# Order of units, turns and value products, and the split of the row maxima, in a styled attention kernel

**Profile.** The page is one execution under the profiler, slowest core; times in us unless marked ns, Lnnn a source line. Parts: engine busy times, 40 slices in busy tenths (PEclk is TensorE's granted clock), DMA queues, the critical chain, the costliest instruction groups (busy, mean ns, idle before and its releaser), DMA issues.

```text
span 467.9 us, 9274 instructions
## 1 busy us (share of the span) xinstructions
PE 428.1 (91%) x3570; PEld 218.1 (47%) x3570; DVE 357.6 (76%) x601; ACT 330.6 (71%) x664; POOL 79.7 (17%) x141
## 2 busy tenths in 40 slices
PE   4879989999999999999999999999999999999887
PEld 3635544444444444444444444444444443334345
DVE  6568897888878788889888888888887879991024
ACT  2321457798878777878789887878787778888660
POOL 6305180000602000002020203021212112000000
PEclk9998997999999999999999999999999999999899
DMA  7427916120437230303334414011030320000013
GB/s 209 129 50 279 190 43 251 35 48 9 141 125 241 105 80 10 74 8 71 148 71 162 100 23 107 19 43 41 16 91 15 94 85 25 4 13 3 18 46 101
DMA packets 22257, 38.85 MB, mean 83 GB/s; under 512 B 5546, under 2 KB 14250, under 8 KB 22214
## 3 DMA queue, kind: packets, MB, share of 16 engines
q1 hardware_dynamic: 20342, 36.95, 28.3%
q10 hardware_dynamic: 1872, 1.31, 1.1%
HBM read 19.92 MB, written 14.93 MB: 74 GB/s over the span
## 4 chain that ended last, share of the span: by engine, by line
PE 68%; DVE 10%; ACT 6%; issue 5%; DMA 4%; POOL 3%; SPq 2%; ACTq 0%; POOLq 0%
PE ps L909 22%; PE ps L859 14%; PE ps L879 14%; PE ps L787 13%; DVE mx L573 7%; ACT prob L726 3%; PE ps L918 3%; ACT ob L669 2%; DMA Wr<-in_L_cond_q_weight_dram 2%; SPq L300 1%; DMA den<-denominators 1%; DMA qst<-mT 1%; PE ps L782 1%; DMA denominators<-ob 1%; PE ps L852 1%
## 5 line engine op out<-in xcount | busy, mean ns | idle before, releaser
L573 DVE TENSOR_REDUCE mx<-ps 128x1 f32<-128x512 f32 x512 | 322.3, 684 | 61.0 <-PE ps L879 58.3
L726 ACT ACTIVATE prob<-ps 128x512 f32<-128x512 f32 x512 | 274.3, 604 | 64.0 <-PE ps L859 59.9
L879 PE MATMUL ps<-kst,qst 48*128 48x512 f32 x512 | 165.0, 445 | 6.5 <-DVE mx L573 4.8
L859 PE MATMUL ps<-qst,kst 51*128 51x512 f32 x512 | 167.0, 461 | 1.2 <-DMA qst<-mT 1.0
L909 PE MATMUL ps<-prob,vv 128*32 128x256 f32 x2048 | 141.5, 389 | 12.7 <-ACT ob L669 10.9
L879 PEld LDWEIGHTS ps<-kst,qst 48*128 48x128 f32 x512 | 74.6, 187 | 60.6 <-DVE mx L573 46.7
L859 PEld LDWEIGHTS ps<-qst,kst 51*128 51x128 f32 x512 | 71.9, 186 | 55.1 <-ACT prob L726 49.1
L909 PEld LDWEIGHTS ps<-prob,vv 128*32 128x32 f32 x2048 | 53.5, 109 | 74.9 <-ACT prob L726 24.4
L457 POOL TENSOR_TENSOR mpc<-nm,zeros 128x16 bf16<-128x16 f32 x16 | 3.5, 220 | 215.8 <-DVE nm L579 215.8
L787 PE MATMUL ps<-xT,WT 128*128 128x256 f32 (+1 forms) x112 | 34.5, 433 | 0.6 <-DVE xT L551 0.4
L787 PEld LDWEIGHTS ps<-xT,WT 128*128 128x128 f32 x112 | 19.1, 189 | 12.9 <-issue 10.3
(11 more groups left out here) (73 smaller groups left out, 225.2 us busy)
## 6 DMA issues: line engine op xcount, KB each, us to landing
qst<-q_pieces SPq DMA_DIRECT2D x30, 192.0 KB, 3.6
kst<-k_pieces SPq DMA_DIRECT2D x30, 192.0 KB, 4.4
q_pieces<-hi SPq DMA_DIRECT2D x4, 1024.0 KB, 4.1
k_pieces<-hi SPq DMA_DIRECT2D x4, 1024.0 KB, 4.9
X<-in_x_dram SPq DMA_DIRECT2D x4, 512.0 KB, 8.1
q_pieces<-lo SPq DMA_DIRECT2D x4, 512.0 KB, 5.0
k_pieces<-lo SPq DMA_DIRECT2D x4, 512.0 KB, 6.7
X<-in_x_dram SPq DMA_DIRECT2D x2, 1024.0 KB, 8.2
```

The lines of the kernel that those rows point to most:

```text
L573: nc.vector.tensor_reduce(mx[:, p % 2, 2 * r + hd:2 * r + hd + 1], ps[:, q % MAX_BANKS], AX.X, ALU.max).then_inc(chunk_taken, 1)
L726: last = nc.scalar.activation(prob[:, v % 4, c, hd], ps[:, bank], ACT.Exp, scale=SCALE)
L859: last = nc.tensor.matmul(ps[:, bank], kst[rows(hd, ROWS), p % SLOTS, s * P:(s + 1) * P].bitcast(F32R), qst[rows(hd, ROWS), p % SLOTS, c * ...
L879: nc.tensor.matmul(ps[:, q % MAX_BANKS], qst[rows(hd, HEAD_ROWS), p % SLOTS, qt * P:(qt + 1) * P].bitcast(F32R), kst[rows(hd, HEAD_ROWS), ...
```

**Timings so far.**

| | before |
|---|---|
| time, median of 3 runs | 471.84 us |
| the profiled execution's own time | 470.01 us |
| its span in the profile | 467.9 us |
| TensorE (PE) busy | 428.1 us, 91% |
| VectorE (DVE) busy | 357.6 us, 76% |
| ScalarE (ACT) busy | 330.6 us, 71% |
| GpSimd (POOL) busy | 79.7 us, 17% |
| granted clock of TensorE, mean | 0.985 |

**Computes.**

```python
# B=2, S=1024, H=256, 16 heads of d=16; s1, s2 = halves of cond
dc = lambda w, s: rsqrt(einsum('oi,bi->bo', w**2, s**2) + 1e-8)      # for q, k, v (s1), w, u (s2)
xn = layernorm(x * s1[:, None, :], eps=1e-5)
q, k = heads((xn @ Wq.T) * dc(Wq, s1)), heads((xn @ Wk.T) * dc(Wk, s1))
v_flat = (xn @ Wv.T) * dc(Wv, s1) * s2
attn = softmax(q @ k.T * d**-0.5)                                    # 1024 x 1024 for each of 32 (b, head)
o = (attn @ heads(v_flat)).reshape(B, S, H)
out = x + (o @ Ww.T) * dc(Ww, s2) + (v_flat @ Wu.T) * dc(Wu, s2)
```

**Change tried.** The negated maxima are split in two float32 pieces by VectorE, right behind their reduction, where GpSimd made three bfloat16 pieces in five operations. The turn is a float32 one. The period's unit stands first, the turn behind it, and in periods with a unit the products with the values of two steps back come later. The units for the turned weights (`wu`, `m`) move from late in the order to its start; what they need (styles, squares, demodulation) moves into the lead, and the normalisation of the second batch (`stats`, `roots`, `norm_apply`) moves out of the lead into the first steps.

```diff
-HEAD_ROWS, MAX_ROWS = 48, 3
+HEAD_ROWS, MAX_ROWS = 48, 2
...
-        mpc = sb("mpc", [P, 2, 2, MAX_ROWS, TB], BF16)
+        mpc = sb("mpc", [P, 2, 2, MAX_ROWS, TB], F32)
...
-        SQUARES_STEP = 10
-
-        rest = [("xt", t) for t in range(TB // 2, TB)] + [("qk", 2, m, n) for m in (Q, K) for n in range(2 * C)]
+        NORM_STEP = STEPS
+
+        rest = [("wu", i, b) for b in range(B) for i in range(2)] + [("m", b, o) for b in range(B) for o in range(HH)]
+        rest += [("xt", t) for t in range(TB // 2, TB)] + [("qk", 2, m, n) for m in (Q, K) for n in range(2 * C)]
         rest += [("v", t) for t in range(TB, NT)] + [("qk", 3, m, n) for m in (Q, K) for n in range(2 * C)]
-        rest += [("wu", i, b) for b in range(B) for i in range(2)] + [("m", b, o) for b in range(B) for o in range(HH)]
-        rest += [("skip", t) for t in range(TB)]
-        rest += [("att", t) for t in range(TB)]
-        beside = {1 + 2 * n: unit for n, unit in enumerate(rest)}
+        rest += [("skip", t) for t in range(TB)] + [("att", t) for t in range(TB)]
+        beside = {2 + 2 * n: unit for n, unit in enumerate(rest)}
...
@@ gpsimd
+            for n in range(4):
+                style(n, W + n // B, n % B)
             style_tokens(2)
             style_tokens(3)
-            for k in (2, 3):
-                inverse_roots(k)
-                shift(k)
+            demodulate_rest()
...
-            def split_max(p):
...
-                nc.gpsimd.tensor_tensor(piece[2], rem[:, 1], zero, ALU.add).then_inc(negmax_split, 1)
...
+            events += [(1.7, "roots", 2), (3.7, "roots", 3)]
...
@@ vector
+            def split_max(p, q):
+
+                i = p % 2
+                dve.wait_ge(chunk_taken, q + 1)
+                nc.vector.tensor_reduce(nm[:, i].rearrange("p h (f q) -> p h f q", f=2),
+                                        mx[:, i].rearrange("p (f k q h) -> p h f q k", f=2, k=C, h=2),
+                                        AX.X, ALU.max, negate=True).then_inc(negmax_ready, 1)
+                dve.wait_ge(negmax_ready, p + 1)
+                if p >= 2:
+                    dve.wait_ge(bank_filled, index[("turn", p - 2)] + 1)
+                nc.vector.tensor_scalar(mpc[:, i, :, HI].bitcast(I32), nm[:, i].bitcast(I32), 12, 12,
+                                        ALU.logical_shift_right, ALU.logical_shift_left).then_inc(msplit_own, 1)
+                dve.wait_ge(msplit_own, p + 1)
+                nc.vector.tensor_tensor(mpc[:, i, :, LO], nm[:, i], mpc[:, i, :, HI], ALU.subtract).then_inc(negmax_split, 1)
...
-            events += [(block_step(6) + 0.1, "stats", 2), (block_step(8) + 0.1, "stats", 3)]
+            events += [(1.1, "stats", 2), (3.1, "stats", 3)]
...
@@ scalar
-            def norm_apply(k):
-                act.wait_ge(drop_ready, k - B + 1)
-                for t in range(k * TB // 2, (k + 1) * TB // 2):
-                    nc.scalar.activation(X[:, t], X[:, t], ACT.Identity, scale=rstd[:, t:t + 1],
-                                         bias=drop[:, t:t + 1]).then_inc(xhat_ready, 1)
-
+            def norm_apply(t):
+                act.wait_ge(drop_ready, 2 * t // TB - 1)
+                nc.scalar.activation(X[:, t], X[:, t], ACT.Identity, scale=rstd[:, t:t + 1],
+                                     bias=drop[:, t:t + 1]).then_inc(xhat_ready, 1)
+
+            SQUARES_AT = index[("qk", 1, Q, 1)]
...
-                if unit == ("qk", 1, Q, 3):
-                    norm_apply(2)
-                if unit == ("qk", 1, K, 1):
-                    norm_apply(3)
...
+                if SQUARES_AT <= n < SQUARES_AT + 4:
+                    i = n - SQUARES_AT
                     squares(i, W + i // B, i % B)
+                if unit[0] == "st" and unit[2:] == (0, 0) and unit[1] in range(NORM_STEP, NORM_STEP + TB):
+                    norm_apply(TB + unit[1] - NORM_STEP)
...
@@ tensor
-                    last = nc.tensor.transpose(ps[0:2 * MAX_ROWS * TB, bank].bitcast(BF16)[:, 0:P],
-                                               mpc[:, p % 2].rearrange("p h c t -> p (h c t)"), identb[:])
+                    last = nc.tensor.transpose(ps[0:2 * MAX_ROWS * TB, bank, 0:P],
+                                               mpc[:, p % 2].rearrange("p h c t -> p (h c t)"), identf[:])
...
             for a in range(0, LAG, 2):
                 b = a + 1
                 q = 2 * (BLOCKS + LEAD) + 4 * a
+                if a in beside:
+                    fill(index[beside[a]])
                 if a % STEPS == TURN_AT and a // STEPS + 1 < PAIRS:
-                    fill(index[("st", a, 0, 0)] - 1)
-                scores(a, 0)
-                if b in beside:
+                    fill(index[("turn", a // STEPS + 1)])
+                if a in beside:
+                    next_chunks(q, 1)
+                    scores(a, 0)
+                    scores(a, 1)
+                    next_chunks(q + 1, 2)
+                    scores(a, 2)
                     values_of(a - 2, (0, 1))
-                    scores(a, 1)
-                    scores(a, 2)
-                    next_chunks(q, 2)
-                    fill(index[beside[b]])
-                    next_chunks(q + 2, 1)
                     scores(a, 3)
+                    next_chunks(q + 3, 1)
                     scores(b, 0)
-                    next_chunks(q + 3, 2)
+                    next_chunks(q + 4, 2)
                     scores(b, 1)
                     values_of(a - 1, (0, 1))
                     scores(b, 2)
-                    next_chunks(q + 5, 1)
                     scores(b, 3)
                     next_chunks(q + 6, 2)
                 else:
+                    scores(a, 0)
                     values_of(a - 2, (0,))
...
```

More of the change, by code:

```diff
@@ L106, in cond_attention @@
         nm = sb("nm", [P, 2, 2, TB], F32)
-        nmr = sb("nmr", [P, 2, 2, 2, TB], F32)
-        mpc = sb("mpc", [P, 2, 2, MAX_ROWS, TB], BF16)
+        mpc = sb("mpc", [P, 2, 2, MAX_ROWS, TB], F32)
         mT = sb("mT", [2 * MAX_ROWS * TB, 2, P], F32)
@@ L168, in cond_attention @@
             p, s = divmod(v, STEPS)
+            if v in beside:
+                banked.append(beside[v])
             if s == TURN_AT and p + 1 < PAIRS and v < LAG:
                 banked.append(("turn", p + 1))
[L171 to L174, removed]
+            banked += [("st", v, c, hd) for c in range(C) for hd in range(2)]
             if s == TURN_AT and p + 1 < PAIRS and v >= LAG:
@@ L333, in _ @@
             events += [(block_step(0) + 0.1 * p, "stacks", p) for p in range(1, PG)]
-            events += [(STEPS * (p - 3) + 0.3, "stacks", p) for p in range(PG, PAIRS)]
+            events += [(max(STEPS * (p - 3) + 0.3, qk_step(p // PG, K) + 3.1), "stacks", p) for p in range(PG, PAIRS)]
             events += [(qk_step(g, m) + 3.0, "pieces", (g, m)) for g in range(1, G) for m in (Q, K)]
-            events += [(STEPS * 3 - 1.6, "x", b) for b in range(B)]
+            events += [(STEPS * 4 - 1.6, "x", b) for b in range(B)]
             events += [(STEPS * (p + 1) + 1.5, "output", p) for p in range(PAIRS - 1)]
@@ L409, in style @@
                                         ALU.mult).then_inc(styled, 1)
[L411 to L415, removed]
             def demodulate_rest():
@@ L436, in shift @@
                 nc.gpsimd.tensor_tensor(drop[:, t], zeros[:, 0:TB // 2], drop[:, t], ALU.subtract).then_inc(drop_ready, 1)
+            inverse_roots(0)
+            pool.wait_ge(sums_ready, 1)
+            demodulate(Q, 2, 0)
+            inverse_roots(1)
+            demodulate(Q, 2, 1)
             pool.wait_ge(lo_ready, 4)
+            for n in range(4):
+                style(n, W + n // B, n % B)
             style_tokens(2)
             style_tokens(3)
-            for k in (2, 3):
-                inverse_roots(k)
-                shift(k)
+            demodulate_rest()
             def split_low(g, m):
@@ L480, in _ @@
             events = [(qk_step(g, m) + 1.8, "low", (g, m)) for g in range(1, G) for m in (Q, K)]
-            events += [(block_step(BLOCKS * p + BLOCKS - 1) + 1.0, "max", p) for p in range(PAIRS)]
-            events += [(block_step(BLOCKS - 1) + 1.1, "style", n) for n in range(4)]
-            events += [(SQUARES_STEP + 8.0, "demodulate", None)]
+            events += [(1.7, "roots", 2), (3.7, "roots", 3)]
             events += [(spread_step(g) + 4.2, "normalise", g) for g in range(G - 1)]
@@ L488, in _ @@
                     split_low(*v)
[L489 to L494, removed]
+                if what == "roots":
+                    inverse_roots(v)
+                    shift(v)
                 if what == "normalise":
@@ L575, in reduce_chunk @@
                 if r == BLOCKS - 1 and hd == 1:
[L576 to L581, removed]
+                    split_max(p, q)
+            def split_max(p, q):
[11 more added lines that the diff above has]
```

(13 more changed lines are left out.)

**Outcome.** The kernel now needs 4.6% more time.

The changed kernel takes 494.41 us (median of 4 runs) beside 472.45 us: 1.0462 times the time of before, with a 95% interval of 1.0406 to 1.0519.

What follows compares the result with a forecast made beforehand. TensorE was taken to set the pace in the steps, so its idle time counted. The terms -7.5 - 5.5 - 2 + 2.4 + 1.5 gave -11 us, from 471.8 to 461 us, range 452 to 470.

Steps and rivals of the forecast that it cites:

- The units are only reordered: In the steps: moving the units was taken as a reordering only, with no term in the sum.
- The sum: Whole kernel: -7.5 - 5.5 - 2 + 2.4 + 1.5 = -11 us, from 471.8 to 461 us.
- 7.5 us of TensorE's waits for the copy of the pair before: Products with the values, 13 of 16 pairs: coming later, they take back about 7.5 of 8.9 us of waits for ScalarE.
- 5.5 us of its waits for GpSimd at the turn of the maxima: Turn of the maxima: standing later, with two VectorE operations replacing GpSimd's five, it saves 5.5 of 5.8 us.
- only 0.6 us of waits for VectorE: In the steps, 200 to 250 us: TensorE's waits for VectorE's reductions come to only 0.6 us.
- The float32 turn: Turn of the maxima: float32 costs an estimated 0.15 us more in each of 16, 2.4 us in all.
- its 2 us: Lead, nearly all VectorE's: about 2 us come off as 3.6 us of statistics move into the first steps.
- The 1.5 us of stalls in the first steps: Steps 1 and 3: some 1.5 us come back as stalls, against the saving in the lead.
- The other side: In the steps: banks fill, about 0.15 us in each of 118, some 17 us, 478 us; slower by over 2%: 0.08.

**Why the prediction was wrong.**

The forecast was 461 us (452 to 470), 11 us faster; the kernel became 4.6% slower, 494.41 us beside 472.45.

- **"The units are only reordered" is the step that failed.** It put at nothing what the moved units (the projections and weight products between the steps) release. Moving the units for the turned weights to the front put the last projection unit from step 55 to 72. Two transfers of 512 KB each, which spread the reciprocals of the softmax sums over 128 partitions, fill the buffer whose pieces that unit still needs. So both went out together, with 768 KB of query and key pieces behind them, just ahead of the 16 KB row of maxima that TensorE needed next. TensorE waited 6.9 us and then ran at half clock for ten. Moving the two spreads alone behind that row brought the two head pairs concerned from 35.1 and 25.5 us to 24.5 each.
- **VectorE's wait for the softmax sums was not among the costs.** In its fixed order VectorE stands at a reciprocal until the sums have come back from memory. It waited 0.5 and 0.8 us before, of which 0.2 us each reached TensorE, and 1.4 and 2.3 us after; each time it arrived 0.8 us earlier behind the copy of the finished pair than before, and at the second the sums also came 0.6 us later. TensorE then waited 1.5 and 2.4 us, with half clock behind each. With only the reciprocals later in VectorE's order, both waits were gone and 12.2 us with them. In the one execution with only the spreads moved, the waits at these places happened to be 1.1 and 0.9 us, and the clock stayed at full: this part of the loss hangs on some tenths of a microsecond.
- **The main cause is these three waits and the half clock behind them**: 24 of the 25.6 us by which the span of the profiled execution grew (the medians differ by 22.0). With both moves made, the kernel takes 1.0053 times the time of before (1.0001 to 1.0106), and its trace shows the clock at full from 100 to 450 us.
- **The sum took back 7.5 us of TensorE's waits for the copy of the pair before, and 5.5 us of its waits for GpSimd at the turn of the maxima. Nearly all of those waits went, but their time did not come off.** An undisturbed pair takes 24.52 us beside 24.70, although TensorE is busy 50.00 of 50 us. The prediction took TensorE's busy time as fixed. The score products of the two heads of a pair lie in opposite halves of the array's rows. The new order puts products of equal halves side by side, six in 1.13 instead of 0.90 us, and a period without waits grew from 5.70 to 6.00 us. The page "TensorE: Matmul & The Clock Gate" of the Trainium skill (section "The mechanism") says that a weight load overlaps with running matmuls only when the row groups differ. The trace fits that with those 0.23 us, but does not tell whether the load or the matmul itself makes them: with alternating halves the six matmuls start two by two in three steps, in the new order in four. Two orders that alternate the halves brought the runs of six in the middle of the period to 0.90 us, but bunched four chunks for three banks in the last run: TensorE waited for VectorE, that run took 1.70 us, and a pair took 25.4 to 25.7 us. So the cost of equal halves is shown, and that an order without it would be faster is not.
- **The turn's 5.5 us had a second wait behind it.** With the split alone moved to VectorE, the turn no longer waits, and the score chunk ahead of it waits 0.49 us for VectorE to free a bank instead, where the turn had waited 0.48 us; a pair takes 24.65 us. The trace of before showed only 0.6 us of waits for VectorE, but what ended last hid what would have ended next.
- **The float32 turn was mis-sized, to little effect**: 273 ns beside 216, 0.06 us each and not 0.15, for which no row was given.
- **Whether the lead, the chunks ahead of the first step, gave its 2 us stays open.** The first copy of a finished pair came 3.5 us later than before in the profiled execution, at 100.4 us. But three runs with the same instructions up to there had it at 101.6 to 110.2 us, and the run with the split alone, with the lead of before, at 104.9 instead of 96.9: the half clock in this stretch lasts from 7 to 31 us, and hides a term of 2 us. The 1.5 us of stalls in the first steps did not show: from 70 us to that copy TensorE waited 0.5 us in all.
- **The other side was seen, but by the wrong way.** The prediction's way to a slower kernel, 478 us, was banks that fill in every period. In the changed kernel's undisturbed pairs there is no such wait; in every period it appears only in the two alternating orders.

**What to carry to other kernels.**

Before units are moved, follow what each one releases: buffers shared under another name, the transfers that wait for them, and which small transfer then stands behind a large one in the queue. A wait of 1.5 us on TensorE may be followed by half clock, and then costs several times itself (5.9 us here). Busy time is not work: TensorE went from 94% to 100% busy with hardly any gain, because the new order made the same matmuls take longer.

**What the runs showed of the hardware.**

- Waits of TensorE of 1.5, 2.4 and 6.9 us were each followed by about ten microseconds at 1.2 GHz; at two of the same places waits of 1.1 and 0.9 us left the clock at full, and so did a wait of 2.0 us at 446 us of the run with both moves. So the length of a wait alone does not tell here whether the clock falls.
- Six score matmuls of 512 columns take 0.90 us with alternating row halves (0 1 0 1 0 1) and 1.13 in the order 0 0 1 1 0 0; four take 0.66 us as 1 0 0 1 and 0.67 as 0 1 0 1.
- A row of 16 KB, issued four microseconds after two spreads of 512 KB on the same queue and behind 768 KB of pieces, landed about 12.8 us after its issue, three behind the second spread; behind one spread alone, in the kernel before, and behind the pieces alone, with the spreads moved, it had cost no wait.
